# Second layer norm split between VectorE and ScalarE, and router logits in two column groups, in a fused graph-attention and mixture-of-experts layer

## The chip, the cores and the metric

The kernel runs on one core of one Trainium2 chip. The metric is the device time of one execution in microseconds (us); the time before is the median of three runs. TensorE (PE) multiplies matrices and transposes, VectorE (DVE) and ScalarE (ACT) do elementwise work, GpSimd (POOL) and SyncE (SP) issue DMAs here. Each engine runs its own instructions in program order and waits on counting semaphores for the others.

## The reference

384 nodes of 1024 features. A layer norm, a graph attention with 16 heads (two projections in a row for q, k and v, a mask from 6144 edges), an output projection and a residual. Then a second layer norm, whose rows feed a router over 16 experts, a shared feed-forward, and the four chosen experts per node:

```
x = x + gnn(_layernorm(x), ...)                  # ends in: out @ wo.T + bo
x = x + ffn(_layernorm(x)[None], ...)[0]

def _layernorm(x, axis=-1, eps=1e-05):
    m = jnp.mean(x, axis=axis, keepdims=True)
    v = jnp.var(x, axis=axis, keepdims=True)
    return (x - m) / jnp.sqrt(v + eps)

# in ffn: xf = normalised rows
logits = xf @ gate_w.T                            # (384, 16)
scores = jax.nn.sigmoid(logits)                   # then group-limited top 4
hg = einsum('nh,eih->nei', xf, Wg); hu = einsum('nh,eih->nei', xf, Wu)
shared = silu(xf @ Ws_g.T) * (xf @ Ws_u.T) @ Ws_d.T
```

## The kernel before, in words

All matrix products take fp32 operands as a high part (rounded, written by ScalarE) and a low part (the rest, written by VectorE), and sum three matmuls, high by high, high by low and low by high (`mm3`, lines 1153 to 1156). The weights come as 280 pieces of 128x1024 (512 KB). SyncE loads piece p into a raw buffer, four in turn up to piece 72, as soon as VectorE has written the low part of piece p-4 (`sp.wait_ge(lo_done, ...)`, lines 338 to 341). `split(p)` stands once in ScalarE's program (L514, the high part) and once in VectorE's (the low part, by way of `rest`, L754). Pieces `P_O` (48) to 55 are the output projection, pieces `P_GU` (56) onward are gate and up weights of the shared feed-forward.

Nodes are three tiles t of 128. `wo_part(t, half, chunks)` sums chunks of the output projection of one tile and one half of 512 columns in a PSUM bank, and counts `wo_done` behind the eighth chunk. The eighth chunk needs the last two heads, whose values leave PSUM by `out_split(15)` on ScalarE (L579) and then on VectorE (L895).

`second_norm(t)` is all VectorE's but for the root: two adds of the projection to the residual `res` (L952), two batch-norm statistics (L774) and their aggregate (L776), the root on ScalarE (`ln_root`, L518), five tiny instructions that refine the inverse root (`newton`, L763 to L767), and the normalised rows (L780), all 1024 columns at once. PE transposes a tile's rows in two halves of four 128x128 blocks (`xT`, L1161; tile 0 is n = 6 and 7, tile 1 is n = 8 and 9, tile 2 is n = 10 and 11), and `xT_split(n)` takes each half out of PSUM, high part on ScalarE (L523), low part on VectorE (L754). The order is written out by hand on each engine. When all twelve low parts are there (`xT_lo`), PE computes the logits, 24 matmuls of 384 columns, and goes on to piece 56 (`project(P_GU)`). ScalarE splits pieces 58 to 63 ahead of the sigmoid of the logits:

```
            for p in range(P_GU + 2, P_GU + GU_AHEAD):
                split(p)
            act.wait_ge(logits_done, 1)
            a.activation(scoreT[:], bank[5][0:EXPERTS, 0:NODES], ACT.Sigmoid).then_inc(score_done, 1)
```

Between piece 56 and piece 57 PE waits for that sigmoid and transposes the scores (L1416). VectorE works out the routing from them, and SyncE, GpSimd and the other engines go on to the experts.

Of the kernel before, what the change touches and what calls it, by code (L numbers as in the profile page):

```python
# [14 lines left out]
P = 128  # L15
# [89 lines left out]
def program(nc, weights, x, biases, bo, gate, gate_bias, etw, edge_cols, edge_rows, out,  # L105
            token_table, xn2_dram, y_dram, mask_dram):
    with ExitStack() as ctx:
        def sb(name, shape, dt, at=ctx):
            return at.enter_context(nc.sbuf_tensor(name, shape, dt))

        def sem(name):
            return ctx.enter_context(nc.semaphore(name))
# [21 lines left out]
        stats = sb("stats", [P, T, 2, 6], F32)  # L134
        mv = sb("mv", [P, T, 2], F32)
        sd = sb("sd", [P, T], F32)
        ln_s = sb("ln_s", [P, 4, T], F32)
        eps_c = sb("eps_c", [P, 1], F32)
        esum = sb("esum", [P, 2, T], F32)
# [67 lines left out]
        c_set, consts = sem("c_set"), sem("consts")  # L207
        v_step = sem("v_step")
        ln_var, ln_sd, xn_done = sem("ln_var"), sem("ln_sd"), sem("xn_done")
        xT_done, xT_hi, xT_lo = sem("xT_done"), sem("xT_hi"), sem("xT_lo")  # L210
        gate_hi, gate_lo = sem("gate_hi"), sem("gate_lo")
        sp_ready, sp_exp, sp_ln = sem("sp_ready"), sem("sp_exp"), sem("sp_ln")
# [53 lines left out]
        def f32(ap):  # L266
            return ap.bitcast(F32)
# [98 lines left out]
        def _(pool):  # L366
# [85 lines left out]
                r = slice(64 * half, 64 * half + 64)  # L452
                pool.dma_start(token_table.rearrange("(p c) a -> p (c a)", p=P)[r], zero_i[r]).then_inc(y_free, 16)
            for t in range(T):
                pool.wait_ge(xn_done, T + t + 1)
# [50 lines left out]
        def _(act):  # L506
            a = nc.scalar

            def split(p):
                r, n = raw_index(p)  # L510
                act.wait_ge(raw_in[r], 16 * n)
                for name, n in slot_free_at(p):
                    act.wait_ge(counts[name], n)
                a.activation(hi(p), raw_of(r), ACT.Copy).then_inc(hi_done, 1)  # L514

            def ln_root(n):
                act.wait_ge(ln_var, n + 1)
                a.activation(sd[:, n % T:n % T + 1], mv[:, n % T, 1:2], ACT.Sqrt, bias=eps_c[:, 0:1]).then_inc(ln_sd, 1)  # L518

            def xT_split(n, dst):  # L520
                t, half = n // 2 % T, n % 2
# [62 lines left out]
            for p in range(PAIRS + 1):  # L584
# [157 lines left out]
        def _(dve):  # L742
# [13 lines left out]
            def split(p):  # L756
                dve.wait_ge(hi_done, p + 1)
                rest(lo(p), raw_of(raw_index(p)[0]), hi(p)).then_inc(lo_done, 1)
# [10 lines left out]
            def norm_rows(n):  # L769

                t = n % T
                xt = res[:, t, :]
                for half in range(2):
                    ins = v.bn_stats(stats[:, t, half, :], xt[:, 512 * half:512 * half + 512])  # L774
                step(ins)
                v.bn_aggr(mv[:, t, :], stats[:, t]).then_inc(ln_var, 1)  # L776
                dve.wait_ge(ln_var, n + 1)
                dve.wait_ge(ln_sd, n - T + 2)
                newton(mv[:, t, 1:2], sd[:, t:t + 1], ln_s[:, :, t:t + 1])
                v.tensor_scalar(rows[:, t, :], xt, mv[:, t, 0:1], ln_s[:, 3, t:t + 1], ALU.subtract,  # L780
                                ALU.mult).then_inc(xn_done, 1)
# [110 lines left out]
            def out_split(h):  # L892
                r, c = 64 * (h % 2), h // 2
                dve.wait_ge(out_hi, h + 1)
                v.scalar_tensor_tensor(out=outT[r:r + 64, 1, c, :], in0=bank[7][r:r + 64, 0:NODES],  # L895
                                       scalar=bias[r:r + 64, 5, c:c + 1], in1=f32(outT[r:r + 64, 0, c, :]),
                                       op0=ALU.add, op1=ALU.subtract).then_inc(out_lo, 1)

            for n in (PAIR0, PAIR0 + 1):
# [1 line left out]
            for p in range(PAIRS + 1):  # L901
# [38 lines left out]
                elif new:  # L940
                    split(P_O + 4)
                    split(P_O + 5)
            out_split(HEADS - 1)
            split(P_GU)
            split(P_GU + 1)


            def second_norm(t):
                for half in range(2):
                    dve.wait_ge(wo_done, 2 * t + half + 1)  # L950
                    at = res[:, t, 512 * half:512 * half + 512]
                    ins = v.tensor_tensor(at, bank[wo_bank(t, half)][:], at, ALU.add)  # L952
                step(ins)
                norm_rows(T + t)

            def add_rows(t):

                dve.wait_ge(xn_done, T + t + 1)
                v.tensor_tensor(res[:, t, :], res[:, t, :], rows[:, t, :], ALU.add)

            second_norm(0)
            second_norm(1)
            xT_split(2 * T, xn2T)
            xT_split(2 * T + 1, xn2T)
            second_norm(2)
            for n in range(2 * T + 2, 4 * T):
                xT_split(n, xn2T)
            for p in range(P_GU + 2, P_GU + 4):
                split(p)
# [180 lines left out]
        def _(pe):  # L1150
# [207 lines left out]


            def xT2(t):  # L1360
                pe.wait_ge(xn_done, T + t + 1)
                for half in range(2):
                    xT(T + t, half)
# [11 lines left out]
            pe.wait_ge(gate_lo, 1)  # L1375
            for c in range(C):
                ins = mm3(bank[5][0:EXPERTS, 0:NODES], gate_r[:, 0, c, :], gate_r[:, 1, c, :], xn2T[:, 0, c, :],
                          xn2T[:, 1, c, :], c == 0, c == C - 1)
            ins.then_inc(logits_done, 1)
# [195 lines left out]
```

## Time and profile before

| | |
|---|---|
| median of 3 runs | 812.48 us (812.11 to 813.11) |
| profiled execution | 812.08 us, of which the span in the profile 810.5 us |
| PE busy | 779.1 us, 96% of the span |
| DVE, ACT, POOL busy | 579.6, 444.6, 173.4 us |

The span is what the profile shows from first to last instruction. PE's busy share is an average; what the stretch around 312 to 347 us looks like, in which the second norm lies, is in the rows below. Times in them are us from the start of the span.

### The profile page before, as it was taken

Reading aid. Unit: us, or ns where it says so; the run is one execution under the profiler, and the core shown is the slowest. Engines: PE = TensorE matmul, PEld = TensorE weight load, DVE = VectorE, ACT = ScalarE, POOL = GpSimd, SP = SyncE. Lnnn points to the kernel's source line nnn. Section 1 sums busy time; section 2 is a strip of 40 time slices with the busy share of each in tenths; the row PEclk is TensorE's granted clock in tenths of the full one; section 3 lists DMA queues with packets and bytes.
Section 4 is the critical chain, followed back from the end, with each engine's and each line's share of the span. In section 5 each row is a group of like instructions: output and inputs, shape, how many; then the busy total and the mean of one; then the engine's idle time right before and its main releaser. Section 6 shows DMA issues by size and latency. Waiting matters only on the chain.

```text
span 810.5 us, 12870 instructions
## 1 busy us (share of the span) xinstructions
PE 779.1 (96%) x3993; PEld 672.4 (83%) x3994; DVE 579.6 (72%) x923; ACT 444.6 (55%) x685; POOL 173.4 (21%) x217
## 2 busy tenths in 40 slices
PE   3999999989999998699999999999999999999998
PEld 3997999979999887499988888888888888888886
DVE  6866744657887855886353955999999984798368
ACT  4432433356666733443244845888888784687440
POOL 4564554301100000007010100111122110011032
PEclk9999999999999999799999999999999999999999
DMA  6543334414442132337763885999999997799147
GB/s 244 188 133 126 105 130 130 159 53 156 166 147 78 53 125 99 116 105 276 296 230 109 312 360 191 359 412 410 408 406 402 405 407 275 235 389 364 74 137 278
DMA packets 52119, 183.34 MB, mean 226 GB/s; under 512 B 8093, under 2 KB 8365, under 8 KB 51909
## 3 DMA queue, kind: packets, MB, share of 16 engines
q1 hardware_dynamic: 41364, 146.52, 49.2%
q0 software_dynamic: 10720, 36.38, 12.1%
q8 instruction: 21, 0.34, 0.2%
q14 instruction: 14, 0.11, 0.0%
HBM read 168.60 MB, written 20.03 MB: 233 GB/s over the span
## 4 chain that ended last, share of the span: by engine, by line
PE 92%; DVE 4%; ACT 1%; DMA 1%; issue 1%; SPq 0%; DVEq 0%; ACTq 0%
PE bank L1154 29%; PE bank L1155 28%; PE bank L1156 28%; PE bank L1384 2%; PE bank L1246 2%; PE bank L1257 2%; PE bank L1424 1%; PE bank L1161 1%; DVE ring_tail L754 1%; DMA res<-x 1%; DVE ring L754 1%; ACT ring_tail L514 1%; DVE stats L774 0%; DVE res L952 0%; DVE rows L780 0%
## 5 line engine op out<-in xcount | busy, mean ns | idle before, releaser
L754 DVE TENSOR_TENSOR ring<-raw_more,ring 128x1024 fp32r<-128x1024 f32 x132 | 152.8, 1219 | 8.2 <-ACT ring L694 8.2
L1154 PE MATMUL bank<-ring,xgT 128*128 128x512 f32 x320 | 131.3, 410 | 0.0
L694 ACT ACTIVATE ring<-raw_more 128x1024 fp32r<-128x1024 f32 x124 | 124.7, 1060 | 5.5 <-PE bank L1156 5.1
L1155 PE MATMUL bank<-ring,xgT 128*128 128x512 f32 x320 | 126.5, 395 | 0.0
L1156 PE MATMUL bank<-ring,xgT 128*128 128x512 f32 x320 | 126.4, 395 | 0.0
L1154 PE MATMUL bank<-ring,ring_tail 128*128 128x384 f32 x352 | 120.9, 343 | 2.0 <-DVE qk L791 1.3
L1156 PE MATMUL bank<-ring,ring_tail 128*128 128x384 f32 x352 | 117.8, 335 | 0.0
L1155 PE MATMUL bank<-ring,ring_tail 128*128 128x384 f32 x352 | 117.8, 335 | 0.0
L754 DVE TENSOR_TENSOR ring<-raw,ring 128x1024 fp32r<-128x1024 f32 x84 | 99.3, 1221 | 9.8 <-ACT ring L694 6.2
L754 DVE TENSOR_TENSOR ring_tail<-raw,ring_tail 128x1024 fp32r<-128x1024 f32 x56 | 73.2, 1314 | 19.0 <-ACT ring_tail L514 19.0
L514 ACT ACTIVATE ring_tail<-raw 128x1024 fp32r<-128x1024 f32 x56 | 58.5, 1054 | 29.1 <-PE bank L1156 27.0
L1156 PEld LDWEIGHTS bank<-ring,xgT 128*128 128x128 f32 x320 | 60.1, 188 | 14.6
L1154 PEld LDWEIGHTS bank<-ring,ring_tail 128*128 128x128 f32 x352 | 66.1, 188 | 7.1 <-issue 3.7
L486 POOL DMA_DIRECT2D y_dram<-y_sb x20 | 11.5, 576 | 277.1 <-ACT y_sb L672 277.1
L1155 PEld LDWEIGHTS bank<-ring,xgT 128*128 128x128 f32 x320 | 60.3, 189 | 11.9
L1154 PEld LDWEIGHTS bank<-ring,xgT 128*128 128x128 f32 x320 | 60.2, 188 | 12.0
L1155 PEld LDWEIGHTS bank<-ring,ring_tail 128*128 128x128 f32 x352 | 66.2, 188 | 0.0
L1156 PEld LDWEIGHTS bank<-ring,ring_tail 128*128 128x128 f32 x352 | 66.1, 188 | 0.0
L694 ACT ACTIVATE ring<-raw 128x1024 fp32r<-128x1024 f32 x64 | 64.1, 1055 | 0.0
L1154 PE MATMUL bank<-ring,actT 128*128 128x512 f32 x160 | 63.3, 395 | 0.0
L1155 PE MATMUL bank<-ring,actT 128*128 128x512 f32 x160 | 63.2, 395 | 0.0
L1156 PE MATMUL bank<-ring,actT 128*128 128x512 f32 x160 | 63.2, 395 | 0.0
(211 smaller groups left out, 1413.1 us busy)
## 6 DMA issues: line engine op xcount, KB each, us to landing
raw<-weights SPq DMA_DIRECT2D x140, 512.0 KB, 4.4
raw_more<-weights SPq DMA_DIRECT2D x132, 512.0 KB, 5.8
y_dram<-y_sb POOLq DMA_DIRECT2D x20, 512.0 KB, 6.9
y_dram<-x POOLq DMA_DIRECT2D x11, 512.0 KB, 3.6
res<-x SPq DMA_DIRECT2D x3, 512.0 KB, 4.0
xn_dram<-rows POOLq DMA_DIRECT2D x3, 512.0 KB, 2.9
out<-res SPq DMA_DIRECT2D x6, 256.0 KB, 4.7
mask_dram<-edge_w,edge_at POOLq DMA_INDIRECT x48
```

The costliest lines, as they stand in the source:

```text
L486: pool.dma_start(y_dram[bass.ds(j, 1)].rearrange("a p n -> (a p) n"), y_sb[:]).then_inc(y_free, 16)
L514: a.activation(hi(p), raw_of(r), ACT.Copy).then_inc(hi_done, 1)
L694: a.activation(hi(dst + k), raw_of(r), ACT.Copy).then_inc(hi_done, 1)
L754: return v.tensor_tensor(dst, src, f32(high), ALU.subtract)
L1154: mm(ps, l_hi, r_hi, start=start, stop=False)
L1155: mm(ps, l_hi, r_lo, start=False, stop=False)
L1156: return mm(ps, l_lo, r_hi, start=False, stop=stop)
L1161: ins = nc.tensor.transpose(xT_bank(2 * n + half)[:, c * P:(c + 1) * P], rows[:, n % T, (4 * half + c) * P:(4 * half + c + 1) * P], ident[:])
L1246: ins = nc.tensor.transpose(turned_bank(h, m)[:, t * P:(t + 1) * P], prob(h // 2, h % 2, t)[:, m * P:(m + 1) * P], ident[:])
L1257: ins = mm(score_bank(t, x)[:, 0:NODES], q[x][:, l, n], k[x][:, r, :], start=(i == 0), stop=(i == 2))
L1384: ins = nc.tensor.transpose(bank[4 + half][:, c * P:(c + 1) * P], xg_raw[:, (4 * half + c) * P:(4 * half + c + 1) * P], ident[:])
L1424: ins = nc.tensor.transpose(bank[2 + half][:, c * P:(c + 1) * P], act_r[:, (2 * half + c) * P:(2 * half + c + 1) * P], ident[:])
```

## The change

The residual add of the second norm also sums its row (`accum_out`), so the mean comes from two partial sums. ScalarE squares the centred rows and sums them, takes the root, and writes the normalised rows in two halves; VectorE keeps the adds, the mean, the refinement of the inverse root, and one more product for the bias. The orders of the three engines are rewritten: the splits of pieces 56 and 57 stand ahead of the last head's `out_split`, which VectorE does in two parts (tile 0's columns first); six matmuls of the last output bank are moved ahead of the wait for that head; the transposes go by half tiles and use other banks; and the logits are computed for the 256 columns of tiles 0 and 1 first, then for tile 2.

```
-            return bank[n if n < 2 * T else (6, 7, 0, 1, 2, 3)[n - 2 * T]]
+            return bank[n if n < 2 * T else (7, 4, 6, 1, 3, 2)[n - 2 * T]]
...
@@ ScalarE
-            out_split(HEADS - 1)
             split(P_GU)
             split(P_GU + 1)
-            ln_root(T)
+            out_split(HEADS - 1)
+            def second_squares(t):
+                act.wait_ge(sum_ready, t + 1)
+                a.activation(rows[:, t, :], res[:, t, :], ACT.Square, bias=mv[:, t, 0:1],
+                             accum_out=ssq[:, t:t + 1]).then_inc(ssq_done, 1)
+                act.wait_ge(ssq_done, t + 1)
+                a.activation(sd[:, t:t + 1], ssq[:, t:t + 1], ACT.Sqrt, bias=eps_c[:, 0:1],
+                             scale=1.0 / F).then_inc(ln_sd, 1)
+            def second_rows(t):
+                act.wait_ge(ln_y, t + 1)
+                for half in range(2):
+                    w = slice(512 * half, 512 * half + 512)
+                    a.activation(rows[:, t, w], res[:, t, w], ACT.Identity, scale=ln_s[:, 3, t:t + 1],
+                                 bias=ln_s[:, 1, t:t + 1]).then_inc(xn_done, 1)
+            second_squares(0)
+            second_squares(1)
+            second_rows(0)
+            second_rows(1)
             xT_split(2 * T, xn2T)
             xT_split(2 * T + 1, xn2T)
-            ln_root(T + 1)
+            second_squares(2)
             xT_split(2 * T + 2, xn2T)
             xT_split(2 * T + 3, xn2T)
-            ln_root(T + 2)
+            second_rows(2)
             xT_split(2 * T + 4, xn2T)
             xT_split(2 * T + 5, xn2T)
             for p in range(P_GU + 2, P_GU + GU_AHEAD):
                 split(p)
-            act.wait_ge(logits_done, 1)
+            act.wait_ge(logits_done, 2)
...
@@ VectorE
+            def second_sum(t, half):
+                dve.wait_ge(wo_done, 2 * t + half + 1)
+                at = res[:, t, 512 * half:512 * half + 512]
+                return v.scalar_tensor_tensor(out=at, in0=bank[wo_bank(t, half)][:], scalar=1.0, in1=at, op0=ALU.mult,
+                                              op1=ALU.add, accum_out=part_sum[:, t, half:half + 1])
+            def second_mean(t):
+                v.tensor_scalar(mv[:, t, 0:1], part_sum[:, t, 0:1], part_sum[:, t, 1:2], -1.0 / F, ALU.add,
+                                ALU.mult).then_inc(sum_ready, 1)
+            def second_scale(t):
+                dve.wait_ge(ssq_done, t + 1)
+                step(v.tensor_scalar(mv[:, t, 1:2], ssq[:, t:t + 1], 1.0 / F, None, ALU.mult))
+                dve.wait_ge(ln_sd, t + 2)
+                newton(mv[:, t, 1:2], sd[:, t:t + 1], ln_s[:, :, t:t + 1])
+                v.tensor_tensor(ln_s[:, 1, t:t + 1], mv[:, t, 0:1], ln_s[:, 3, t:t + 1], ALU.mult).then_inc(ln_y, 1)
...
@@ TensorE
+            def logits(n):
+                for c in range(C):
+                    ins = mm3(bank[5][0:EXPERTS, n], gate_r[:, 0, c, :], gate_r[:, 1, c, :], xn2T[:, 0, c, n],
+                              xn2T[:, 1, c, n], c == 0, c == C - 1)
+                ins.then_inc(logits_done, 1)
+            wo_part(2, 1, range(2))
             wo_ready(C - 1)
-            for t, half in ((0, 0), (0, 1), (1, 0), (1, 1), (2, 0)):
+            wo_part(0, 0, range(C - 1, C))
+            wo_part(0, 1, range(C - 1, C))
+            pe.wait_ge(out_lo, HEADS + 1)
+            for t, half in ((1, 0), (1, 1), (2, 0)):
                 wo_part(t, half, range(C - 1, C))
-            wo_part(2, 1, range(4))
+            wo_part(2, 1, range(2, 5))
             xT2(0)
-            wo_part(2, 1, range(4, C))
+            wo_part(2, 1, range(5, C))
             xT2(1)
+            pe.wait_ge(gate_lo, 1)
+            pe.wait_ge(xT_lo, 2 * T + 4)
+            logits(slice(0, 2 * P))
             xT2(2)
             pe.wait_ge(xT_lo, 4 * T)
+            logits(slice(2 * P, NODES))
```

On TensorE, around the transposes of tiles 1 and 2 and the logits, the kernel before has these rows (bank 5 takes the logits, `ident` is the identity of a transpose):

```order
L1161 MATMUL bank0<-ident,rows 128x128 [waits xn_done]
L1161 MATMUL bank0<-ident,rows 128x128 x3
L1161 MATMUL bank1<-ident,rows 128x128 x4
L1161 MATMUL bank2<-ident,rows 128x128 [waits xn_done]
L1161 MATMUL bank2<-ident,rows 128x128 x3
L1161 MATMUL bank3<-ident,rows 128x128 x4
L1154 MATMUL bank5<-ring,gate_r 16x384 [waits gate_lo,xT_lo]
```

The changed kernel has these in the same place, where the first row with 256 columns is the first of 24 such matmuls:

```order
L1186 MATMUL bank6<-ident,rows 128x128 [waits xn_done]
L1186 MATMUL bank6<-ident,rows 128x128 x3
L1186 MATMUL bank1<-ident,rows 128x128 [waits xn_done]
L1186 MATMUL bank1<-ident,rows 128x128 x3
L1179 MATMUL bank5<-ring,gate_r 16x256 [waits xT_lo,gate_lo]
...
L1186 MATMUL bank3<-ident,rows 128x128 [waits xn_done]
L1186 MATMUL bank3<-ident,rows 128x128 x3
L1186 MATMUL bank2<-ident,rows 128x128 [waits xn_done]
L1186 MATMUL bank2<-ident,rows 128x128 x3
L1179 MATMUL bank5<-ring,gate_r 16x128 [waits xT_lo]
```

Tile 2's transposes (banks 3 and 2) now stand behind the 24 matmuls of the first logits group and their wait.

On VectorE, from tile 1's last partial sum on, the changed kernel has these rows (L956 the add with its sum, L960 the mean, L966 to L969 the scale, whose middle rows are left out, L772 a low part out of a transpose's bank):

```order
L772 TENSOR_TENSOR ring<-bank7,ring 128x4x128 [waits xT_hi]
L956 SCALAR_TENSOR_TENSOR res,part_sum<-bank3,res 128x512 [waits wo_done]
L960 TENSOR_SCALAR mv<-part_sum 128x1 [waits v_step]
L772 TENSOR_TENSOR ring<-bank4,ring 128x4x128 [waits xT_hi]
L772 TENSOR_TENSOR ring<-bank6,ring 128x4x128 [waits xT_hi]
L966 TENSOR_SCALAR mv<-ssq 128x1 [waits ssq_done]
...
L969 TENSOR_TENSOR ln_s<-mv,ln_s 128x1 [waits v_step]
L772 TENSOR_TENSOR ring<-bank1,ring 128x4x128 [waits xT_hi]
L772 TENSOR_TENSOR ring<-bank3,ring 128x4x128 [waits xT_hi]
```

The low part out of bank 1, the second half of tile 1 and the last that the first logits group waits for, stands behind the scale of tile 2.

On ScalarE, behind the last head's `out_split`, the changed kernel has:

```order
L630 ACTIVATE rows,ssq<-res,mv 128x1024 [waits sum_ready]
L633 ACT_TABLE_LOAD
L633 ACTIVATE sd<-ssq,eps_c 128x1 [waits ssq_done]
L630 ACTIVATE rows,ssq<-res,mv 128x1024 [waits sum_ready]
L633 ACTIVATE sd<-ssq,eps_c 128x1 [waits ssq_done]
L640 ACTIVATE rows<-res,ln_s 128x512 [waits ln_y]
L640 ACTIVATE rows<-res,ln_s 128x512
```

Before, the table load stood right behind the splits of pieces 56 and 57, ahead of the first root's wait; now it stands between the first square and the first root.

## Rows read from the trace of the kernel before

**Rows 1.** The page, part 4: the chain that ended last, by engine.

```profile
PE 92%; DVE 4%; ACT 1%; DMA 1%; issue 1%; SPq 0%; DVEq 0%; ACTq 0%
```

**Rows 2.** Window 345 to 800, PE alone: length, busy, clock, DMA share, GB/s.

```profile
345.00:800.00 455.00, 455.00 (x2187) 1.00 0.79 300
```

**Rows 3.** Who waited for whom, 300 to 350: us in total, times, longest.

```profile
PE bank L1161 <- DVE rows L780: 7.6, 3, 5.1
...
PE bank L1154 <- DVE ring L895: 1.4, 1, 1.4
```

**Rows 4.** Timeline of PE, 300 to 352: start, us, line, [idle before].

```profile
312.56 0.34 PE L1156 MATMUL bank<-probT,ring 128*128 128x384 f32 x1
314.32 0.47 PE L1154 MATMUL bank<-ring 128*128 128x512 f32 x1 [1.42 <-DVE ring L895]
...
320.31 0.39 PE L1156 MATMUL bank<-ring_tail,ring 128*128 128x512 f32 x1
322.15 1.09 PE L1161 MATMUL bank<-ident,rows 128*128 128x128 f32 x8 [1.45 <-DVE rows L780]
...
327.12 1.09 PE L1161 MATMUL bank<-ident,rows 128*128 128x128 f32 x8 [1.12 <-DVE rows L780]
333.29 1.97 PE L1161 MATMUL bank<-ident,rows 128*128 128x128 f32 x8 [5.08 <-DVE rows L780]
336.67 0.50 PE L1154 MATMUL bank<-ring,gate_r 128*16 128x384 f32 x1 [1.41 <-DVE ring L754]
...
342.80 0.34 PE L1154 MATMUL bank<-ring 128*128 128x384 f32 x1
...
347.06 0.36 PE L1416 MATMUL bank<-ident,scoreT 16*128 16x16 f32 x3
```

**Rows 5.** Timeline of VectorE, tile 2's norm and what follows.

```profile
331.45 0.16 DVE L763 RECIPROCAL ln_s<-sd 128x1 f32<-128x1 f32 x1 [0.43 <-ACT sd L518]
...
332.42 0.81 DVE L780 TENSOR_SCALAR rows<-res,mv,ln_s 128x1024 f32<-128x1024 f32 x1
...
335.93 0.69 DVE L754 TENSOR_TENSOR ring<-bank,ring 128x512 fp32r<-128x512 f32 x1 [0.16 <-ACT ring L523]
336.87 1.23 DVE L754 TENSOR_TENSOR ring<-raw,ring 128x1024 fp32r<-128x1024 f32 x1 [0.25 <-ACT ring L514]
```

**Rows 6.** Timeline of ScalarE, tile 2's last half up to the sigmoid.

```profile
335.30 0.60 ACT L523 ACTIVATE ring<-bank 128x512 fp32r<-128x512 f32 x1 [0.26 <-PE bank L1161]
...
341.57 1.06 ACT L514 ACTIVATE ring_tail<-raw 128x1024 fp32r<-128x1024 f32 x1 [1.90 <-DMA raw<-weights]
343.88 1.06 ACT L514 ACTIVATE ring<-raw 128x1024 fp32r<-128x1024 f32 x1 [1.25 <-DMA raw<-weights]
344.96 1.28 ACT L640 ACT_TABLE_LOAD   x1
346.25 0.48 ACT L640 ACTIVATE scoreT<-bank 16x384 f32<-16x384 f32 x1
```

**Rows 7.** Windows: length, PE, PEld, DVE, ACT, POOL busy, clock, DMA share, GB/s.

```profile
330.50:333.00 2.50, 0.00 (x0) 0.00 (x0) 1.86 (x8) 0.29 (x1) 0.00 (x0) 0.54 0.00 0
...
336.50:340.50 4.00, 3.83 (x13) 1.71 (x14) 3.75 (x5) 3.17 (x4) 0.00 (x0) 0.50 0.26 87
...
341.00:343.00 2.00, 2.00 (x14) 1.22 (x12) 2.00 (x3) 1.06 (x1) 0.00 (x0) 1.00 0.69 231
```

**Rows 8.** Groups by shape, whole span: busy, mean ns, idle before.

```profile
L514 ACT ACTIVATE ring<-raw 128x1024 fp32r<-128x1024 f32 x20 | 20.7, 1056 | 19.9 <-DMA raw<-weights 17.1 <-issue 2.8
L573 ACT ACTIVATE rows<-rows,nmax 128x384 f32<-128x384 f32 x24 | 14.5, 608 | 1.0 <-DVE nmax L881 1.0
...
L834 DVE SCALAR_TENSOR_TENSOR dup_junk<-bank,pid,tri 128x512 bf16<-128x512 f32 x12 | 8.9, 744 | 0.0
...
L573 ACT ACTIVATION_READ_ACCUMULATOR rows<-rows,nmax 128x1 f32 x24 | 4.6, 190 | 0.0
...
L834 DVE DVE_READ_ACCUMULATOR dup_junk<-bank,pid,tri 128x1 f32 x48 | 3.9, 82 | 0.0
```

More of the change, by code:

```diff
@@ L136, in program @@
         sd = sb("sd", [P, T], F32)
+        part_sum = sb("part_sum", [P, T, 2], F32)
+        ssq = sb("ssq", [P, T], F32)
         ln_s = sb("ln_s", [P, 4, T], F32)
@@ L209, in program @@
         ln_var, ln_sd, xn_done = sem("ln_var"), sem("ln_sd"), sem("xn_done")
+        ln_y = sem("ln_y")
+        sum_ready, ssq_done = sem("sum_ready"), sem("ssq_done")
         xT_done, xT_hi, xT_lo = sem("xT_done"), sem("xT_hi"), sem("xT_lo")
@@ L454, in _ @@
             for t in range(T):
-                pool.wait_ge(xn_done, T + t + 1)
+                pool.wait_ge(xn_done, T + 2 * t + 2)
                 pool.dma_start(xn2_dram[t * P:(t + 1) * P, :], rows[:, t, :]).then_inc(xn2_stored, 16)
@@ L514, in split @@
                 a.activation(hi(p), raw_of(r), ACT.Copy).then_inc(hi_done, 1)
-            def ln_root(n):
-                act.wait_ge(ln_var, n + 1)
-                a.activation(sd[:, n % T:n % T + 1], mv[:, n % T, 1:2], ACT.Sqrt, bias=eps_c[:, 0:1]).then_inc(ln_sd, 1)
             def xT_split(n, dst):
@@ L767, in newton @@
                 step(v.tensor_tensor(y, c, r, ALU.mult))
[L769 to L781, printed above, removed]
             def xT_split(n, dst):
@@ L890, in normalise, with out_split @@
                     v.tensor_scalar(prob(p, x, t), prob(p, x, t), erec[:, x, t:t + 1], None, ALU.mult).then_inc(p_done, 1)
-            def out_split(h):
+            def out_split(h, n=slice(0, NODES)):
                 r, c = 64 * (h % 2), h // 2
                 dve.wait_ge(out_hi, h + 1)
-                v.scalar_tensor_tensor(out=outT[r:r + 64, 1, c, :], in0=bank[7][r:r + 64, 0:NODES],
-                                       scalar=bias[r:r + 64, 5, c:c + 1], in1=f32(outT[r:r + 64, 0, c, :]),
+                v.scalar_tensor_tensor(out=outT[r:r + 64, 1, c, n], in0=bank[7][r:r + 64, n],
+                                       scalar=bias[r:r + 64, 5, c:c + 1], in1=f32(outT[r:r + 64, 0, c, n]),
                                        op0=ALU.add, op1=ALU.subtract).then_inc(out_lo, 1)
@@ L942, in _ @@
                     split(P_O + 5)
-            out_split(HEADS - 1)
             split(P_GU)
             split(P_GU + 1)
[L948 to L954, printed above, removed]
+            out_split(HEADS - 1, slice(0, P))
@@ new lines, in _ @@
+            out_split(HEADS - 1, slice(P, NODES))
+            def second_sum(t, half):
[6 more added lines that the diff above has]
+                                ALU.mult).then_inc(sum_ready, 1)
@@ L956, in add_rows @@
+            def second_scale(t):
[4 more added lines that the diff above has]
+                v.tensor_tensor(ln_s[:, 1, t:t + 1], mv[:, t, 0:1], ln_s[:, 3, t:t + 1], ALU.mult).then_inc(ln_y, 1)
             def add_rows(t):
-                dve.wait_ge(xn_done, T + t + 1)
+                dve.wait_ge(xn_done, T + 2 * t + 2)
@@ L959, in add_rows @@
                 v.tensor_tensor(res[:, t, :], res[:, t, :], rows[:, t, :], ALU.add)
-            second_norm(0)
-            second_norm(1)
+            second_sum(0, 0)
+            step(second_sum(0, 1))
+            second_mean(0)
+            second_sum(1, 0)
+            step(second_sum(1, 1))
+            second_mean(1)
+            second_scale(0)
+            second_sum(2, 0)
+            second_scale(1)
             xT_split(2 * T, xn2T)
+            step(second_sum(2, 1))
+            second_mean(2)
@@ L964, in _ @@
             xT_split(2 * T + 1, xn2T)
-            second_norm(2)
-            for n in range(2 * T + 2, 4 * T):
+            xT_split(2 * T + 2, xn2T)
+            second_scale(2)
+            for n in range(2 * T + 3, 4 * T):
                 xT_split(n, xn2T)
@@ L1360, in xT2 @@
             def xT2(t):
-                pe.wait_ge(xn_done, T + t + 1)
                 for half in range(2):
+                    pe.wait_ge(xn_done, T + 2 * t + half + 1)
                     xT(T + t, half)
+            def logits(n):
[4 more added lines that the diff above has]
+            wo_part(2, 1, range(2))
             wo_ready(C - 1)
-            for t, half in ((0, 0), (0, 1), (1, 0), (1, 1), (2, 0)):
+            wo_part(0, 0, range(C - 1, C))
+            wo_part(0, 1, range(C - 1, C))
+            pe.wait_ge(out_lo, HEADS + 1)
+            for t, half in ((1, 0), (1, 1), (2, 0)):
                 wo_part(t, half, range(C - 1, C))
-            wo_part(2, 1, range(4))
+            wo_part(2, 1, range(2, 5))
             xT2(0)
-            wo_part(2, 1, range(4, C))
+            wo_part(2, 1, range(5, C))
             xT2(1)
+            pe.wait_ge(gate_lo, 1)
+            pe.wait_ge(xT_lo, 2 * T + 4)
+            logits(slice(0, 2 * P))
             xT2(2)
             pe.wait_ge(xT_lo, 4 * T)
[L1375 to L1379, printed above, removed]
+            logits(slice(2 * P, NODES))
             def x_turn(j):
```

## The prediction

> **What bounds the kernel now.** I read the chain that ended last first: TensorE is 92% of it [rows 1], and from 345 us to 800 us it never stops [rows 2]. So a microsecond won or lost before 345 us arrives at the end whole, and one moved on another engine counts only if TensorE waits for it. The waits between 300 and 350 us and TensorE's own timeline then show where it does wait [rows 3, 4]: 1.42 us for the last head's low part, 1.45, 1.12 and 5.08 us for the three tiles' rows, 1.41 us for the last transposed half. The clock is the second loss: it falls to half in the 5.08 us idle and is still at half in the logits until about 341 us [rows 7], so the eight transposes take 1.97 us instead of 1.09 and the logits run from 336.67 to 342.80, 6.1 us [rows 4].
>
> The point from which everything shifts alike is the transposes of the scores at 347.06 us [rows 4]. Two lines meet there. TensorE's: last low part, logits, piece 56, done near 346.96. ScalarE's: last high part done at 335.90 (335.30 + 0.60), six weight splits, of which the last two wait 1.90 and 1.25 us for their weights, a table load, and the sigmoid that ends at 346.73 [rows 6]. The weights it waits for, pieces 62 and 63, are loaded only once VectorE has written the low parts of 58 and 59, which it begins at 336.87, right behind the last transposed half [rows 5]. So the sigmoid comes 10.83 us after the last high part, however short the logits are, and today both lines are level within 0.3 us.
>
> **The change, step by step** (times in us from the span's start).
>
> *The last head.* Values end at 312.90. With the splits of 56 and 57 done in ScalarE's and VectorE's idle time ahead, and 128 columns instead of 384 to take first, TensorE would be free to go on near 314.0. It fills the gap with the six matmuls moved forward (0.23 each, from 27 between 314.32 and 320.31 [rows 4]) until 314.1. The first bank is complete at 315.0, the last of these five at 317.9, and the three chunks put behind them end at 319.8.
>
> *The adds.* One add with its sum: 0.74, and 0.08 to read the sum, taken from the nearest VectorE instruction with such a sum over 512 columns [rows 8]. Both of tile 0 end at 316.5, the mean at 316.7.
>
> *The squares.* The trace has none. Bounds: 1.06, a plain ScalarE copy of 1024 columns, and 1.3, an exponential of 384 with bias (0.61) scaled on by the copy's 1 ns a column [rows 8]; I take 1.15, and 0.1 for reading the sum (0.19, half of it overlapped). That gives 317.9. Behind it stands the table load, 1.28 [rows 6], which was hidden before and now isn't; then the root 0.3: 319.5. VectorE's five refining instructions take 0.97 (331.45 to 332.42 [rows 5]), one more product 0.2 and a handover of 0.1: 320.8. ScalarE is by then in tile 1's square and root until 321.0; then two halves of rows at 0.6 each (0.55 to 0.7 by the same bounds) for tile 0: 321.7 and 322.3. Before, these rows were there at 322.1: no gain for tile 0.
>
> *Tile 1* is ready at 324.1, but its transposes stand behind nine matmuls of the last output bank that begin only after tile 0's transposes: 325.1, and TensorE is idle from about 326.0.
>
> *Tile 2.* Add 325.9, mean 326.2, square 327.5, root 327.8, then on ScalarE one half of tile 1 (0.6, 328.3), its low part on VectorE (0.7, 329.0), and only then the scale (1.3, 330.3). Rows at 331.0 and 331.6, before 333.2: 1.6 to 2.2 won. Tile 1's second low part stands behind that scale too and ends at 330.9.
>
> *The logits.* That low part is what the first group waits for. TensorE begins it at 330.9 after some 4.9 idle, nearly the 5.08 of before, so I expect the clock at half again. A matmul of 384 columns took 0.32 at half clock and 0.175 at full (24 in 6.1 across the two [rows 4, 7]); 256 columns by proportion 0.213 and 0.12. Twenty-four at half take 5.1: 336.0. Tile 2's transposes, whose rows have lain ready since 331.6, stand behind them. This is the step on which the forecast rests. Before, the clock was back at about 340.9, after 4.3 of unbroken work since 336.67 and 7.6 after the restart at 333.29 [rows 4, 7]. By the first the group ends at 335.7 and the transposes run at full clock: the last high part is done 1.85 later (half the transposes and their latency 0.7, two ScalarE halves), at 337.5. By the second everything is at half: 336.0 + 2.0 + 0.6 = 338.6. Before it was 335.90. So the last transposed half comes **1.6 to 2.7 late**, I take 2.0.
>
> *The second group* has 128 columns, a shape the trace lacks. Bounds: 0.06 (a third of the full-clock 384) and 0.32, the whole half-clock 384. With 0.11, the pace of a 128-column transpose (1.09 for eight, with 0.33 latency), it is 2.6. From 338.6 for the last low part TensorE is at 341.2 and through piece 56 (4.2) at 345.4, while the sigmoid ends 10.83 after 337.9, at 348.7. So TensorE waits 3.3 for it: what the shorter last group saves is lost to ScalarE's queue. At the transposes' pace it is free; only from about 0.25 a matmul does it cost.
>
> The page "TensorE: Matmul & The Clock Gate" of the Trainium skill, section "Back-to-back issue gap", puts a matmul at columns over the clock, 107 ns for 128 columns at 1.2 GHz and 56 ns at 2.4. By that figure, an estimate, the second group takes 1.3 or 2.6, and the sum stays as it is.
>
> **Sum.** The sigmoid, and TensorE at the scores' transposes, move from 347.06 to about 349.1: +2.0. Own time of the profiled execution 812.08 (span 810.5 and 1.58 around it) gives 814.1; the median of the three lies 0.4 above that execution: **814.5 us**. The case's own range, with 0.6 for the guessed durations on the way to 330.9, is +0.9 to +3.4.
>
> **Rivals.**
> *Level.* The clock is still full at 330.9, or the norm is a microsecond shorter than costed. For it: idles of 1.45 and 1.12 left the clock full. Against: nearly the same idle cost it before. The first group then takes 2.9, the last high part is done at 335.6, and the sigmoid is 0.3 earlier; with some of each, -0.4 to +0.9: 812.1 to 813.4.
> *Faster.* The weights for pieces 62 and 63 are no wait for the sigmoid, because they land sooner relative to the last half. Then TensorE's own line decides: 345.4 instead of 346.96, about -1.6, 810.9; with the 0.06 matmul and a first group at full clock -5, 807.5. For it: the DMA engines are idle at that time [rows 7]. Against: both waits of 1.90 and 1.25 are for these very loads [rows 6], whose trigger, VectorE's low part of 58, doesn't move relative to the last half. They would have to land over 3.3 earlier.
> *Narrow matmuls are dear.* If 256 and 128 columns cost as much as 384 at half clock (0.32), the first group takes 7.7, the last high part is done near 340.5, the second group again 7.7, and TensorE is through piece 56 at 353: +6, 818.5. For it: the shape is untried here. Against: 384 and 512 columns are priced by their columns.
> *A stop behind the table load.* The page "ScalarE: Activation LUTs" of the Trainium skill, section "What ACT_TABLE_LOAD costs", adds 1.38 us of drain to the 1.28 of the load. As a mechanism here: ScalarE would stand still between load and root, and everything down to 330.9 would be that much later, +3.4, 815.9. The trace speaks against it: the sigmoid starts at 346.25, 0.01 after its load ended, and the load starts 0.02 after the split [rows 6].
>
> **How the numbers follow.** The measurement of this kernel can tell 0.2%, 1.6 us, from no change. Chances: the first case 0.70, level 0.13, faster 0.06, narrow matmuls dear 0.08, stop behind the load 0.03. Of the first, +0.9 to +3.4, I put 0.50 above +1.6 and 0.20 below. Slower is 0.50 + 0.08 + 0.03 = 0.61; no change 0.20 + 0.12; faster 0.07. The range leaves out the faster case and the far end of dear matmuls: 812.2 to 816.8.
>
> **What would show it.** Right: an idle of about 5 us before the first logits group, half clock in it, tile 2's transposes starting within 0.1 us of its end near 336 with their rows ready 4 us before; the sigmoid 10.8 us after the last high part; TensorE idle 2 to 4 us before the scores' transposes, and no wait after. Wrong: the 256-column group starting before 329, a clock at full in it, or piece 63 taken by ScalarE well under 5 us after VectorE begins the low part of 59 (before, 343.88 against 336.87 for the low part of 58). The weakest numbers are the ScalarE durations, which enter three times in a row, and the moment the clock comes back.

## The result and the profile after

The changed kernel takes 814.53 us (median of 7 runs, 812.95 to 816.06) against 811.7 us (810.9 to 813.11) for the kernel before timed beside it: ratio **1.0033, interval 1.0023 to 1.0043**, slower by 2.8 us between the medians and by 2.7 by the ratio. The profiled execution has a span of 813.5 us against 810.5.

The timeline of TensorE in the changed kernel, 308 to 354 us (start, us, line, idle before). L1181 on `probT` is the last values' last matmul, L1186 the transposes, L1450 those of the scores:

```profile
312.41 0.34 PE L1181 MATMUL bank<-probT,ring 128*128 128x384 f32 x1
312.59 0.39 PE L1179 MATMUL bank<-ring_tail,ring 128*128 128x512 f32 x1
...
313.95 0.42 PE L1179 MATMUL bank<-ring 128*128 128x512 f32 x1
...
321.61 1.83 PE L1186 MATMUL bank<-ident,rows 128*128 128x128 f32 x8 [2.01 <-ACT rows L640]
...
326.24 1.04 PE L1186 MATMUL bank<-ident,rows 128*128 128x128 f32 x8
332.17 0.37 PE L1179 MATMUL bank<-ring,gate_r 128*16 128x256 f32 x1 [4.89 <-DVE ring L772]
...
336.44 1.03 PE L1186 MATMUL bank<-ident,rows 128*128 128x128 f32 x8
339.05 0.23 PE L1179 MATMUL bank<-ring,gate_r 128*16 128x128 f32 x1 [1.57 <-DVE ring L772]
...
340.49 0.39 PE L1179 MATMUL bank<-ring 128*128 128x384 f32 x1
...
348.84 0.35 PE L1450 MATMUL bank<-ident,scoreT 16*128 16x16 f32 x3 [3.97 <-ACT scoreT L658]
```

The wait for the last head is gone (1.42 us in [rows 4]). Tile 2's transposes start at 336.44, right behind the first logits group, 3.15 later than before (333.29 in [rows 4]), and a new wait of 3.97 us stands before the scores.

ScalarE in the same stretch (L640 rows, L523 high part of a transposed half, L518 a weight split, L658 the sigmoid):

```profile
316.54 1.15 ACT L630 ACTIVATE rows<-res,mv 128x1024 f32<-128x1024 f32 x1 [3.18 <-DVE mv L960]
317.60 0.19 ACT L630 ACTIVATION_READ_ACCUMULATOR rows<-res,mv 128x1 f32 x1
317.80 1.28 ACT L633 ACT_TABLE_LOAD   x1
...
331.46 1.52 ACT L640 ACTIVATE rows<-res,ln_s 128x512 f32<-128x512 f32 x2 [1.50 <-DVE ln_s L969]
337.07 1.08 ACT L523 ACTIVATE ring<-bank 128x512 fp32r<-128x512 f32 x2 [4.09 <-PE bank L1186]
...
343.83 1.06 ACT L518 ACTIVATE ring_tail<-raw 128x1024 fp32r<-128x1024 f32 x1 [1.88 <-DMA raw<-weights]
345.94 1.06 ACT L518 ACTIVATE ring<-raw 128x1024 fp32r<-128x1024 f32 x1 [1.05 <-DMA raw<-weights]
347.01 1.28 ACT L658 ACT_TABLE_LOAD   x1
348.31 0.48 ACT L658 ACTIVATE scoreT<-bank 16x384 f32<-16x384 f32 x1
```

These answer to [rows 6]. Tile 2's first rows are ready at 332.2 and lie for over 4 us until TensorE takes them. The last high part ends at 338.15 and the sigmoid at 348.79, 10.64 later; the two waits for weights are there as before.

Windows of the changed kernel (length, PE, PEld, DVE, ACT, POOL busy, clock, DMA share, GB/s), to be read beside [rows 7]:

```profile
322.00:325.00 3.00, 3.00 (x12) 2.48 (x11) 0.72 (x4) 2.74 (x5) 1.12 (x2) 0.50 0.43 175
327.50:332.00 4.50, 0.00 (x0) 0.00 (x0) 2.77 (x10) 2.97 (x6) 0.00 (x0) 1.00 0.00 0
332.50:335.00 2.50, 2.50 (x14) 1.68 (x12) 0.00 (x0) 0.48 (x1) 0.53 (x1) 0.50 0.26 105
...
349.50:352.00 2.50, 2.50 (x9) 2.50 (x9) 2.26 (x9) 2.18 (x4) 0.00 (x0) 0.50 0.91 339
```

The clock is at half in three places: behind tile 0's wait, in the first group, and behind the wait for the sigmoid. From 353 us on TensorE never waits again.

Executions reach this stretch at different times (the last values' last matmul starts between 311.32 and 313.95 in the fourteen traces), so I count from the start of the last values' last matmul to the scores' transposes: 34.50 us before (312.56 to 347.06, [rows 4]) and 36.43 after (312.41 to 348.84), +1.93. From there to the first transposes for the experts it is 60.69 before and 62.22 after, +1.53: that is the half clock, since the twelfth matmul behind the scores' first starts 1.52 later than before and nothing is added behind it. Of the +3.46, 0.15 is an earlier start, and 0.3 comes back in the experts.

### The profile page after: what moved, and what is told of

Its sections match the earlier page's. It is cut to its first block, busy times and chain, and to the rows that moved or that the text cites. A ratio compares the mean times of both kernels' runs of the same rounds, so it can differ in the third digit from the quotient of the medians.

```text
span 813.5 us, 12934 instructions
## 1 busy us (share of the span) xinstructions
PE 780.4 (96%) x4017; PEld 676.0 (83%) x4018; DVE 573.7 (71%) x927; ACT 452.5 (56%) x697; POOL 177.1 (22%) x217
## 4 chain that ended last, share of the span: by engine, by line
PE 93%; ACT 2%; DVE 2%; DMA 1%; issue 1%; SPq 0%; ACTq 0%; DVEq 0%
PE bank L1179 29%; PE bank L1181 28%; PE bank L1180 28%; PE bank L1418 2%; PE bank L1271 2%; PE bank L1282 2%; PE bank L1458 1%; PE bank L1186 1%; DMA res<-x 1%; DMA raw<-weights 1%; ACT rows L630 0%; PE bank L1192 0%; ACT ring_tail L518 0%; DVE res L956 0%; DVE dup_junk L838 0%
## 5 line engine op out<-in xcount | busy, mean ns | idle before, releaser
L772 DVE TENSOR_TENSOR ring<-raw_more,ring 128x1024 fp32r<-128x1024 f32 x132 | 152.8, 1220 | 8.2 <-ACT ring L712 8.2
L1181 PE MATMUL bank<-ring,xgT 128*128 128x512 f32 x320 | 126.5, 395 | 0.0
L1181 PE MATMUL bank<-ring,ring_tail 128*128 128x384 f32 x352 | 118.0, 335 | 0.0
L772 DVE TENSOR_TENSOR ring<-raw,ring 128x1024 fp32r<-128x1024 f32 x84 | 99.3, 1221 | 10.6 <-ACT ring L712 6.2
L772 DVE TENSOR_TENSOR ring_tail<-raw,ring_tail 128x1024 fp32r<-128x1024 f32 x56 | 72.5, 1302 | 19.4 <-ACT ring_tail L518 19.4
L518 ACT ACTIVATE ring_tail<-raw 128x1024 fp32r<-128x1024 f32 x56 | 58.5, 1054 | 29.1 <-PE bank L1181 27.0
L1181 PEld LDWEIGHTS bank<-ring,xgT 128*128 128x128 f32 x320 | 60.0, 188 | 14.5
L1181 PEld LDWEIGHTS bank<-ring,ring_tail 128*128 128x128 f32 x352 | 66.1, 188 | 0.0
L1181 PE MATMUL bank<-ring,actT 128*128 128x512 f32 x160 | 63.2, 395 | 0.0
```

Source lines behind the costliest of these rows:

```text
L772: return v.tensor_tensor(dst, src, f32(high), ALU.subtract)
L1181: return mm(ps, l_lo, r_hi, start=False, stop=stop)
```

## The experiments

Each kernel was timed against the kernel before, on the same chip. The chip differs between some of the rows, so the ratios are what to compare. "Scores at" is the distance just defined, in us, read from one execution; before it is 34.50, and the changed kernel has 36.43.

| kernel | ratio to before | scores at |
|---|---|---|
| changed kernel | 1.0033 (1.0023 to 1.0043) | 36.43 |
| one logits group | 0.9974 (0.9964 to 0.9984) | 33.39 |
| two groups, transposes ahead | 0.998 (0.9967 to 0.9993) | 32.08 |
| sigmoid first | 1.0009 (0.9998 to 1.002) | 31.46 |
| logits wait filled | 1.0023 (1.0013 to 1.0034) | 34.48 |
| score wait filled | 1.0014 (1.0004 to 1.0024) | 35.19 |
| orders only, old norm | 0.9972 (0.996 to 0.9984) | 32.52 |
| one group, table preloaded | 0.9954 (0.9941 to 0.9968) | 31.86 |
| one group, wait filled | 0.997 (0.996 to 0.998) | 31.64 |
| combined | **0.992 (0.9904 to 0.9936)** | 27.70 |
| two groups, both queues freed | 0.9955 (0.9939 to 0.997) | 31.22 |
| old norm, combined | 0.9946 (0.9932 to 0.996) | 29.94 |
| combined, nothing filled | 0.9937 (0.9923 to 0.995) | 29.91 |

One of these distances needs care. In the changed kernel's trace tile 0's eight transposes and the first few of the nine matmuls behind them ran at half clock. In the seven other traces with the same wait of 2.0 us ahead of them (one group, transposes ahead, sigmoid first, both waits filled, one group with its wait filled, both queues freed) they did not. The kernel with the score wait filled is the changed kernel unaltered up to its wait for the sigmoid, so it is a second reading of that stretch:

```profile
313.95 0.34 PE L1181 MATMUL bank<-probT,ring 128*128 128x384 f32 x1
323.14 1.36 PE L1186 MATMUL bank<-ident,rows 128*128 128x128 f32 x8 [2.01 <-ACT rows L640]
332.53 0.37 PE L1179 MATMUL bank<-ring,gate_r 128*16 128x256 f32 x1 [5.07 <-DVE ring L772]
336.66 1.03 PE L1186 MATMUL bank<-ident,rows 128*128 128x128 f32 x8
349.14 0.35 PE L1453 MATMUL bank<-ident,scoreT 16*128 16x16 f32 x3 [0.60 <-ACT scoreT L658]
```

Here the scores come at 35.19, 0.69 later than before and not 1.93. So 1.24 of the changed kernel's 36.43 belongs to that execution, and a distance compared with 36.43 carries it. How often the changed kernel runs that way is not shown.

**One logits group.**

```
-            pe.wait_ge(xT_lo, 2 * T + 4)
-            logits(slice(0, 2 * P))
             xT2(2)
             pe.wait_ge(xT_lo, 4 * T)
-            logits(slice(2 * P, NODES))
+            logits(slice(0, NODES))
```

> The changed kernel with one logits group of 384 columns behind tile 2's transposes, as before the change; all else stays changed. My theory (the first group stands in front of tile 2's transposes and so delays the last high part, and with it the sigmoid): transposes start at about 332.2 us instead of 336.4, last high part done near 334.8 instead of 338.2, sigmoid near 345.5, TensorE through piece 56 near 345.8, so no wait of 4 us and no half clock behind it. Scores turned near 345.9, 1.2 before the kernel before: ratio to before 0.9985. Rival, that the norm on ScalarE or the new orders cost the time and not the column groups: ratio stays near 1.003. Rival, that the sigmoid's queue alone counts: the same 1.0033.

TensorE's timeline in it:

```profile
330.71 1.94 PE L1186 MATMUL bank<-ident,rows 128*128 128x128 f32 x8 [5.32 <-ACT rows L640]
334.06 0.50 PE L1179 MATMUL bank<-ring,gate_r 128*16 128x384 f32 x1 [1.41 <-DVE ring L772]
345.28 0.36 PE L1448 MATMUL bank<-ident,scoreT 16*128 16x16 f32 x3
```

No wait before the scores is left, and it is 0.26% faster than before, a little more than expected: the two column groups cost 0.59% of the time, 4.8 us, and everything else in the change gains 2.1 (0.26%).

**Two groups, transposes ahead.** Is it the cut or the order?

```
+            xT2(2)
             logits(slice(0, 2 * P))
-            xT2(2)
             pe.wait_ge(xT_lo, 4 * T)
```

> The changed kernel with both logits groups kept and only tile 2's transposes moved ahead of the first group. If the loss of 4.8 us is the order alone (the transposes behind 24 matmuls), it is gone: last high part where one group alone has it, about 21.4 us behind the last values, first group in the wait for the last low part, second group 1.4 us behind it, TensorE's line about 1 us ahead of one group alone, scores at 32.2 to 33.4 us: ratio 0.9965 to 0.9974. If cutting the logits in two is itself dear (half clock in the first group, a wait behind it), the ratio stays above 0.999.

0.998: the one moved line wins back 0.53%, 4.3 us, of the 4.8. So nearly all of it is the order. The ratio lies just above the range that I gave for this case, and its interval reaches to 0.9993, so by time alone the cut itself isn't cleared. The traces say where the rest goes: the scores are 1.31 earlier than with one group, as the second group is short, but TensorE again waits for the sigmoid and pays half clock behind it (62.22 us to the experts instead of 60.67), 0.24 in all:

```profile
343.83 0.35 PE L1450 MATMUL bank<-ident,scoreT 16*128 16x16 f32 x3 [2.00 <-ACT scoreT L658]
```

**Orders only.** The kernel before, with these edits and nothing of the new norm:

```
-            out_split(HEADS - 1)
             split(P_GU)
             split(P_GU + 1)
+            out_split(HEADS - 1, slice(0, P))
+            out_split(HEADS - 1, slice(P, NODES))
...
+            wo_part(2, 1, range(2))
             wo_ready(C - 1)
```

(on ScalarE `out_split` stays whole, behind the two splits).

> The kernel before with its old norm, its old transposes and one logits group, and only the order around the last head changed: splits of pieces 56 and 57 ahead of the last out_split, that split in two parts on VectorE, and six matmuls of the last output bank ahead of its wait. My theory: the VectorE chain of the three norms starts at 315.0 us instead of 317.0 and all of it moves, so the scores are turned 2.0 earlier relative to the last values (32.5 us instead of 34.5): ratio 0.9975, all of what the changed kernel with one group has won, and the norm on ScalarE bought nothing by itself. Rival (the norm's split over two engines is what won there): ratio 0.999 to 1.

Its tile 2 is transposed at

```profile
331.19 1.97 PE L1162 MATMUL bank<-ident,rows 128*128 128x128 f32 x8 [5.07 <-DVE rows L780]
```

that is 18.81 us behind its last values (312.38), against 18.82 with the new norm and one group (330.71 less 311.89) and 20.73 before. The rival falls: what was won was won by the order around the last head. The norm on two engines, as it stands in the change, is worth nothing that these runs can tell (0.9972 without it, 0.9974 with it).

**Sigmoid first.** ScalarE takes the sigmoid ahead of the splits of 62 and 63:

```
-            for p in range(P_GU + 2, P_GU + GU_AHEAD):
+            for p in range(P_GU + 2, P_GU + 6):
                 split(p)
             act.wait_ge(logits_done, 2)
             a.activation(scoreT[:], ...)
+            for p in range(P_GU + 6, P_GU + GU_AHEAD):
+                split(p)
```

> The changed kernel with ScalarE's sigmoid of the logits ahead of the splits of pieces 62 and 63, two logits groups kept. My theory (the sigmoid is late because it stands behind two splits that wait for their weights): sigmoid ends near 343.7 us instead of 348.8, TensorE, through piece 56 at 344.7, does not wait; scores turned near 344.8, 2.3 before the kernel before, and no half clock behind: ratio 0.997. Rival, that something else holds the sigmoid or that the later low parts of pieces 62 and 63 stop TensorE further on: TensorE waits elsewhere for a like time, ratio 1.001 to 1.003.

The wait before the scores is gone and they come 5.0 earlier than in the changed kernel's trace (3.7 earlier than its second reading), but the ratio is 1.0009: the miss is the rival that I had named. TensorE waits again at the ranks of the experts,

```profile
358.18 0.40 PE L1430 MATMUL bank<-rt,tri 128*128 128x16 f32 x2 [1.80 <-DVE rt L1045]
```

because VectorE's routing stands behind its low parts of the same two pieces:

```profile
346.73 1.22 DVE L774 TENSOR_TENSOR ring<-raw,ring 128x1024 fp32r<-128x1024 f32 x1
347.87 0.20 DVE L1029 COPY sc<-bank 128x48 f32<-128x48 f32 x1
```

The scores had been turned at 343.34; VectorE looks at them at 347.87. The profiled execution is the fastest of its twelve (810.43 us, median 812.29), so this timeline shows the least that was lost.

**Two groups, both queues freed.** As above, and VectorE's low parts of 62 and 63 moved behind `sel_done`, the choice of experts.

> The changed kernel, two logits groups kept, with the sigmoid ahead of ScalarE's splits of pieces 62 and 63 and, unlike the run with that alone, VectorE's low parts of these two behind the choice of experts. If the 1.8 us wait for VectorE's choice of experts ate the rest of that run's gain, it is gone now: scores turned about 31.5 us after the last values as there, no wait of TensorE between them and the experts, 3 us less than the kernel before: ratio 0.9965. If something else gave it back, the ratio stays at 1.0009.

```profile
343.32 0.35 PE L1454 MATMUL bank<-ident,scoreT 16*128 16x16 f32 x3
```

TensorE no longer waits behind the scores (60.66 us to the experts), and the ratio is 0.9955 instead of 1.0009. So the sigmoid's place on ScalarE and those two low parts' place on VectorE together cost the changed kernel 0.8%. The sigmoid's place alone gave 0.24% of it; the low parts' place alone was not run.

**The clock.** Two kernels give TensorE matmuls whose results aren't used, in the wait for the first logits group (40) and in that for the sigmoid (30):

```
+            for _ in range(40):
+                mm(bank[0][0:EXPERTS, 0:256], gate_r[:, 0, 0, :], gate_r[:].rearrange("p h c n -> p (h c n)"),
+                   start=True, stop=True)
             pe.wait_ge(xT_lo, 2 * T + 4)
```

> The changed kernel with 40 extra matmuls of the first group's shape (16 x 256, result unused, bank 0) in TensorE's 4.9 us wait ahead of the first logits group, so that it does not go idle. If the half clock in that group is a real part of the loss: group takes 2.8 us instead of 4.3, last high part 1.4 earlier, ratio about 1.0016. If the order alone counts and the clock is hidden elsewhere: ratio stays 1.0033.

> The changed kernel with 30 extra matmuls of 16 x 256 (result unused, bank 4) in TensorE's 4.0 us wait for the sigmoid. The scores' transposes stay where they are, 348.8 us, since the sigmoid does not move. If the half clock behind that wait (the next ten matmuls at 0.32 us instead of 0.175) reaches the end, the time falls by 1.3 to 1.5 us: ratio about 1.0016. If TensorE would have met a later wait anyway: ratio stays 1.0033.

With the logits wait filled the group starts at full clock and tile 2's transposes come 2.8 behind its start instead of 4.3:

```profile
330.48 0.29 PE L1179 MATMUL bank<-ring,gate_r 128*16 128x256 f32 x1 [0.43 <-DVE ring L772]
333.27 1.03 PE L1186 MATMUL bank<-ident,rows 128*128 128x128 f32 x8
346.46 0.50 PE L1453 MATMUL bank<-ident,scoreT 16*128 16x16 f32 x3 [4.70 <-ACT scoreT L658]
```

The wait before the scores grows to 4.70, and 1.8 us of half clock stay behind it (62.49 us to the experts). The ratio falls to 1.0023, less than expected, and its interval overlaps that of the changed kernel: that this clock costs much at the end is not shown. The trace shows the step that the expectation lacked. The last high part did come 1.4 earlier, 23.01 us behind the last values instead of 24.44 in the second reading. But ScalarE then waited longer for its two weights:

```profile
341.16 1.06 ACT L518 ACTIVATE ring_tail<-raw 128x1024 fp32r<-128x1024 f32 x1 [2.38 <-DMA raw<-weights]
343.56 1.06 ACT L518 ACTIVATE ring<-raw 128x1024 fp32r<-128x1024 f32 x1 [1.34 <-DMA raw<-weights]
```

The second reading has 1.78 and 1.20 there. The sigmoid ended 11.42 behind the last high part instead of 10.69, and the scores were only 0.7 earlier. With the score wait filled the ratio falls to 1.0014, as expected, and the path from scores to experts is back at 60.66 us: there the half clock does reach the end, though the two intervals still touch (1.0024 and 1.0023).

**One group, wait filled.** The same 40 matmuls ahead of tile 2's transposes.

> The changed kernel with one logits group and 40 extra matmuls of 16 x 256 (result unused) in TensorE's 5.3 us wait ahead of tile 2's transposes. If the half clock is a real part of what is left: transposes 1.1 us instead of 1.9, logits 4.2 instead of 6.1, TensorE's line 2.8 earlier, the sigmoid's 0.9 earlier with 1.2 to spare, so the scores 2.1 earlier than with one group alone: ratio 0.995. If the clock were hidden by the sigmoid's line: ratio 0.9965 to 0.9974.

0.997, no better than one group alone. TensorE's line came forward past the sigmoid's, so it waited, and went to half clock behind a wait of only 1.60:

```profile
343.29 0.36 PE L1451 MATMUL bank<-ident,scoreT 16*128 16x16 f32 x3 [1.60 <-ACT scoreT L658]
...
344.29 0.52 PE L1179 MATMUL bank<-ring 128*128 128x384 f32 x1
```

The scores were 1.75 earlier, and 1.54 of it was given back behind them (62.21 us to the experts). My expectation had left that cost out, for the second time.

**One group, table preloaded.**

```
+            a.activation(sd[:, 0:1], eps_c[:, 0:1], ACT.Sqrt, bias=eps_c[:, 0:1])
             second_squares(0)
```

> The changed kernel with one logits group and an unused root of one column ahead of the first square, so that the table load falls in ScalarE's wait of 3.2 us for the first mean. My theory: 1.28 us leave the path of tile 0's rows, its transposes and the nine matmuls behind them, and with it of all that follows: 1.25 less than with one group alone, ratio 0.996. Rival (tile 0's rows are not on the path of tile 2): ratio stays 0.9974.

```profile
320.28 1.36 PE L1187 MATMUL bank<-ident,rows 128*128 128x128 f32 x8 [0.73 <-ACT rows L640]
329.90 1.94 PE L1187 MATMUL bank<-ident,rows 128*128 128x128 f32 x8 [5.31 <-ACT rows L640]
```

0.9954, 1.6 us less than one group alone. Tile 0's wait shrinks from 2.01 to 0.73 and tile 2's transposes start 17.54 us behind the last values (329.90 less 312.36) instead of 18.82: the 1.28 of the load was on the path in full. The page "ScalarE: Activation LUTs" of the Trainium skill, section "What ACT_TABLE_LOAD costs", adds 1.38 us of drain to it; the changed kernel's trace has the root at 319.10, 0.02 after the load's end, and shows none.

**Combined**, and its two relatives. One group, table preloaded, 40 matmuls in the wait, the scale of tile 2 ahead of the low part of tile 1 that stood before it, and both queues freed; then the old norm, whose table load is hidden anyway, with the new order around the last head, one group, the 40 matmuls and both queues freed; then the combined kernel without the 40 matmuls.

```
             xT_split(2 * T + 1, xn2T)
-            xT_split(2 * T + 2, xn2T)
             second_scale(2)
-            for n in range(2 * T + 3, 4 * T):
+            for n in range(2 * T + 2, 4 * T):
```

> One logits group, the unused root ahead, the 40 extra matmuls, the scale of tile 2 ahead of tile 1's low parts on VectorE, the sigmoid ahead of the splits of pieces 62 and 63, and VectorE's low parts of these two behind the choice of experts. If the theory of two lines (TensorE's: last low part, logits, piece 56; ScalarE's and VectorE's: waits for two weights) is right, all gains add: 1.25 + 1.2 + 2.8 earlier on TensorE's line, no wait at the scores and none for the routing: about 5 us less than one group alone, ratio near 0.9915. If the low parts put off stop the projections or the loads later, TensorE waits between 350 and 400 us and the ratio is 0.993 to 0.996.

> The old norm on VectorE with the new order around the last head, 40 extra matmuls of 16 x 256 (result unused) ahead of tile 2's transposes, the sigmoid ahead of the splits of pieces 62 and 63, and VectorE's low parts of these two put off. If the norm on two engines is worth nothing even where it has its table load and its scale in time, this is level with the combined kernel: 0.992. My expectation is that it is worth 2.3 us there (rows of tile 2 at 18.8 us behind the last values against 16.6): scores at 30.0 us, ratio 0.9945.

> The combined kernel without the 40 extra matmuls: one group, root ahead, scale of tile 2 ahead of tile 1's low parts, sigmoid and low parts of pieces 62 and 63 put as there. The half clock comes back in the transposes and most of the logits: 2.8 us more than with them, scores at 30.5 us behind the last values, ratio 0.9955. If the extra matmuls bought nothing: 0.992.

```profile
328.85 1.03 PE L1190 MATMUL bank<-ident,rows 128*128 128x128 f32 x8
331.45 0.35 PE L1183 MATMUL bank<-ring,gate_r 128*16 128x384 f32 x1 [1.57 <-DVE ring L775]
339.93 0.36 PE L1455 MATMUL bank<-ident,scoreT 16*128 16x16 f32 x3
```

The combined kernel takes 804.51 us against 811.8 beside it, 0.8% less than before and 1.1% less than the changed kernel, and beats both. With the old norm it is 0.9946, as expected; without the unused matmuls 0.9937, less of a loss than the 0.9955 that I expected. In profiles: scores at 27.70, 29.94 and 29.91. So in the traces the norm on two engines is worth 2.2 us once its table load and its scale are out of the way, and keeping the clock up also 2.2. By the ratios it is 0.26% (2.1 us) and 0.17% (1.4 us), each with intervals that overlap, so the size of either at the end is open.

## Why the prediction was right, and where it was not

The time and the direction are as forecast, 814.5 us and slower by over 0.2%. The mechanism of the first case is shown by the runs: with tile 2's transposes ahead of the first group the time is 4.3 us less, and with sigmoid and low parts freed 6.3 us less. But the sum was +2.0 us and the profile shows +3.0 (2.8 by the medians), and some of its terms were off against each other.

- *The last head*: TensorE on at 313.95 (forecast 314.1). Held.
- *The squares*: 1.15 us and 0.19 to read the sum, the load in full, tile 0's rows at 321.5 and 322.3 (forecast 321.7, 322.3). Held; two halves of rows took 1.50 instead of 1.2.
- *Tile 0's transposes and the nine matmuls at full clock*: **failed.** Behind a wait of 2.01 they ran at half, 1.83 us for eight and 0.43 a matmul for four, so the last bank was complete near 326.4 instead of 325.1, and everything to the first group came 1.3 late: 332.17, not 330.9. It is not in every execution: in the second reading of the changed kernel, and in the six other traces with that wait, the eight took 1.36 or 1.37.
- *The first group*: half clock in it, as forecast, but back after 3.2 of work, earlier than both of my bounds (4.3 and 7.6). It took 4.27 instead of 4.8 to 5.1. The two misses largely cancelled: last high part at 338.15, forecast 337.5 to 338.6.
- *"1.6 to 2.7 late"*, the step on which the forecast rests: right in kind, **luck in size.** Counted from the last values, the last high part ends 2.40 later than before in the changed kernel's trace (25.74 against 23.34), but 1.30 of that is particular to this execution, 1.18 of it by the first group's start, from the slow tile 0 that no term foresaw. In the second reading it ends at 24.44, 1.10 late and below the range, as the first group took 4.13 and the transposes and splits behind it 1.73.
- *The second group*: 0.06 a matmul, the lower bound; I took 0.11. As forecast it changed nothing, since TensorE waited 3.97 for the sigmoid (forecast 3.3).
- *Sigmoid's line*: 10.64 behind the last high part (10.83), scores at 348.84 (349.1).
- *"Everything shifts alike" from the scores on*: **mis-sized.** No wait follows, but the wait of 3.97 is itself followed by half clock, 1.52 us by the profile and 1.5 by the run with that wait filled (0.19%). The sum had this term at nothing. Set beside the 0.69 us by which the scores are late in the second reading, it is the larger part of the loss.

The rivals: level failed on the clock; faster failed on the sigmoid's line (with that line and the low parts freed, the two groups are indeed faster than before, 0.9955); dear narrow matmuls and a stop behind the table load are both excluded by the timeline. That the absolute time is met to 0.03 us is luck: the kernel before has a median of 811.7 in the longer set, 0.8 under the one that I added to, and the increment was 0.8 too small.

What stays open is why the clock falls behind one wait of 2.01 us and not behind another of the same length; no run here controls it. Single executions of one kernel differ by over 2 us (808.34 to 811.97 with one group), and how much of that is the clock is not shown.

## What to carry to other kernels

Before work is cut into parts on an in-order engine, look at what then stands behind the first part: here 24 matmuls moved ahead of eight transposes whose result two other engines waited for. Where two lines meet level, a gain on one is a wait at the meeting point, and a wait of TensorE can cost more than its length, when the work behind it runs at half clock (1.52 us behind the wait of 3.97; nothing behind those of 1.45 and 1.12 before). When short work stands behind a wait for a load in one engine's queue, look for the same load ahead of the next step in the other engine's queue: here moving the sigmoid alone gained 0.24%, and moving the low parts as well 0.78%. And when one trace is compared with another, look for a second trace of the same stretch first: 1.24 us of the changed kernel's delay was in one execution of two.

## What the runs showed of the hardware

In the changed kernel the granted clock stayed full through an idle stretch and fell as work resumed: 1.00 from 327.5 to 332.0 with TensorE idle, 0.50 from 332.5; before, it fell inside the idle stretch [rows 7]. Behind a wait of 2.0 us at tile 0 it fell in one trace of eight; before the scores it fell behind waits of 2.00 (343.83, transposes ahead) and 1.60 (343.29, one group, wait filled). fp32r matmuls of 128 columns start every 0.06 us at full clock (24 from 339.05 to 340.43), of 256 columns every 0.213 at half and 0.115 at full, so for these, with 16 result rows, the price follows the columns down to 128.
